# Cross attention's keys and values prepared during the receptance layer in front of it

### What is the reference?

```python
# receptance: 32 blocks of 256 tokens, each with the token before it
xr, xk = mu_r * x + (1 - mu_r) * x_prev, mu_k * x + (1 - mu_k) * x_prev
x = x + sigmoid(xr @ W_r) * (square(relu(xk @ W_k)) @ W_v)
# cross attention: keys and values are inputs of shape (1, 512, 128), the same for all 32 blocks
q = relu(xn @ Wq.T + bq)
k = relu(keys @ Wk.T + bk)
v = relu(values @ Wv.T + bv)
x = x + xn + softmax(q @ k.T / sqrt(8)) @ v    # per head
```

### Which lines change?

The preparation of the cross attention's keys and values moves into a class, CrossKeys, whose pieces are called at the end of steps -1 to 3 of the first receptance layer, one stage for each step, all in PSUM bank 7 (before: banks 0 to 3). Loads, write and stacking transfers are issued from that layer too. The split becomes a function outside the attention. The arithmetic is the same.

```diff
-    def layer(occasion, earlier, before):
+    def layer(occasion, earlier, before, aside=None):
...
                     m.then_inc(v_ps, 1)
+                if aside and isinstance(s, int):
+                    aside.pe(eng, s)
...
                     n.normalise_act(eng, s + 5, g + 5, v1, shift_done, g + 6)
+                if aside and isinstance(s, int):
+                    aside.act(eng, s)
...
                     n.variance(eng, g + 6, u)
+                if aside and isinstance(s, int):
+                    aside.dve(eng, s)
...
+                if aside and isinstance(s, int):
+                    aside.pool(eng, s)
...
+        def sp(eng):
+            before(eng)
+            aside.sp(eng)
...
+def split(pool, e, src, parts, left, done, count, last):
+    for c in range(PIECES):
+        now = src if c == 0 else left(c - 1)
+        if c:
+            pool.wait_ge(done, count + 2 * c)
+        alone(pool, e)
+        e.nc.gpsimd.tensor_copy(parts(c), now).then_inc(done if c + 1 < PIECES else last, 1)
+        if c + 1 < PIECES:
+            pool.wait_ge(done, count + 2 * c + 1)
+            e.nc.gpsimd.tensor_tensor(left(c), now, parts(c), ALU.subtract).then_inc(done, 1)
+class CrossKeys:
+    BANK = 7
+    FIRST = -1
+    def __init__(self, e, sem):
+        self.e = e
+        s = lambda name: sem("cross_" + name)
+        self.kv_in, self.kv_T, self.kv_copy, self.kv_ps = s("kv_in"), s("kv_T"), s("kv_copy"), s("kv_ps")
+        self.kv_k, self.kv_v, self.kv_part, self.kv_split = s("kv_k"), s("kv_v"), s("kv_part"), s("kv_split")
+        self.kv_wrote, self.kv_stacked = s("kv_wrote"), s("kv_stacked")
+    def pe(self, eng, s):
+        e = self.e
+        nc, bank, tiles = e.nc, e.bank[self.BANK], range(S_CROSS // P)
+        i = s - self.FIRST
+        if i in (0, 1):
+            eng.wait_ge(self.kv_in, 32)
+            after(eng, self.kv_copy, i)
+            for t in tiles:
+                m = nc.tensor.transpose(bank[:, t * P:(t + 1) * P], e.c_in[:, i, t, :], e.ident)
+            m.then_inc(self.kv_T, 1)
+        if i == 2:
+            eng.wait_ge(self.kv_copy, 2)
+            nc.tensor.matmul(bank[:, :], e.wT[:, W_CK, :], e.c_T[:, 0, :], start=True, stop=True).then_inc(self.kv_ps, 1)
+        if i == 3:
+            eng.wait_ge(self.kv_k, 1)
+            for t in tiles:
+                m = nc.tensor.matmul(bank[:, t * P:(t + 1) * P], e.c_T[:, 1, t * P:(t + 1) * P], e.wT[:, W_CV, :], start=True, stop=True)
+            m.then_inc(self.kv_ps, 1)
+    def act(self, eng, s):
+        e = self.e
+        i = s - self.FIRST
+        if i in (0, 1):
+            eng.wait_ge(self.kv_T, i + 1)
+            e.nc.scalar.activation(e.c_T[:, i, :], e.bank[self.BANK][:, :], ACT.Copy).then_inc(self.kv_copy, 1)
+        if i == 2:
+            eng.wait_ge(self.kv_ps, 1)
+            e.nc.scalar.activation(e.c_k[:, :], e.bank[self.BANK][:, :], ACT.Relu, bias=e.bias_col[:, C_CK:C_CK + 1]).then_inc(self.kv_k, 1)
+    def dve(self, eng, s):
+        e = self.e
+        if s - self.FIRST == 4:
+            tiles = S_CROSS // P
+            eng.wait_ge(self.kv_ps, 2)
+            src = e.bank[self.BANK][:, :].rearrange("p (t d) -> p t d", d=P)
+            bias = e.bias_row[:, R_CV:R_CV + P].unsqueeze(1).to_broadcast([P, tiles, P])
+            e.nc.vector.tensor_tensor(e.c_v[:, :, :], src, bias, ALU.add).then_inc(self.kv_v, 1)
+            eng.wait_ge(self.kv_v, 1)
+            for t in range(tiles):
+                o = e.nc.vector.tensor_scalar(e.a_v_cross[:, t, :, 0:AD], e.c_v[:, t, :].rearrange("p (h d) -> p h d", d=AD), 0.0, None, ALU.max)
+            o.then_inc(self.kv_v, 1)
+    def pool(self, eng, s):
+        e = self.e
+        if s - self.FIRST == 4:
+            eng.wait_ge(self.kv_k, 1)
+            split(eng, e, e.c_k[:, :], lambda c: e.c_kpart[:, c, :], lambda c: e.c_left[:, c, :], self.kv_part, 0, self.kv_split)
+    def sp(self, eng):
+        e = self.e
+        for i, src in enumerate((e.keys, e.values)):
+            eng.dma_start(e.c_in[:, i, :, :], src.rearrange("b (t p) d -> p (b t) d", p=P)).then_inc(self.kv_in, 16)
+        eng.wait_ge(self.kv_split, 1)
+        eng.dma_start(e.bounce_kv.rearrange("c p t -> p c t"), e.c_kpart[:, :, :]).then_inc(self.kv_wrote, 16)
+        eng.wait_ge(self.kv_wrote, 16)
+        for r in range(PIECES):
+            for c in range(PIECES):
+                k0 = (r * PIECES + c) * AD
+                eng.dma_start(e.a_ks_cross[k0:k0 + AD, :, :].rearrange("d h t -> d (h t)"),
+                              e.bounce_kv[r].rearrange("(d h) t -> d (h t)", h=AH)).then_inc(self.kv_stacked, 16)
...
-        if cross:
-            eng.wait_ge(kv_in, 32)
-            for i in range(2):
-                for t in range(KT):
-                    m = nc.tensor.transpose(bank[i][:, t * P:(t + 1) * P], e.c_in[:, i, t, :], e.ident)
-                m.then_inc(kv_T, 1)
-            eng.wait_ge(kv_copy, 2)
-            nc.tensor.matmul(bank[2][:, :], wT[:, wk, :], e.c_T[:, 0, :], start=True, stop=True).then_inc(kv_ps, 1)
-            for t in range(KT):
-                m = nc.tensor.matmul(bank[3][:, t * P:(t + 1) * P], e.c_T[:, 1, t * P:(t + 1) * P], wT[:, wv, :], start=True, stop=True)
-            m.then_inc(kv_ps, 1)
...
-        if cross:
-            for i in range(2):
-                eng.wait_ge(kv_T, i + 1)
...
-        def new_values():
...
-            if cross and isinstance(s, int) and s == base - 4:
-                new_values()
...
-            if cross and isinstance(s, int) and s == base - 5:
-                eng.wait_ge(kv_k, 1)
...
-        if cross:
-            for i, src in enumerate((e.keys, e.values)):
...
+            elif kind == "R" and occasion == 0:
+                layer = forms[kind](occasion, earlier, before, CrossKeys(e, sem))
```

More of the change, by code:

```diff
@@ L943, in body @@
                     nc.gpsimd.tensor_tensor(x, x, e.r_g[:, u, :].rearrange("p (j d) -> p j d", j=J), ALU.add).then_inc(res_done, 1)
+                if aside and isinstance(s, int):
+                    aside.pool(eng, s)
             steps(eng, *PIPE, body)
-        return Layer(pe=pe, act=act, dve=dve, pool=pool, res_done=res_done, count=base + NB)
+        def sp(eng):
+            before(eng)
+            aside.sp(eng)
+        return Layer(pe=pe, act=act, dve=dve, pool=pool, sp=sp if aside else None, res_done=res_done, count=base + NB)
     return layer
@@ L1010, in attention @@
         added = S("added")
-        kv_in, kv_T, kv_copy, kv_ps = S("kv_in"), S("kv_T"), S("kv_copy"), S("kv_ps")
-        kv_k, kv_v, kv_part, kv_split, kv_wrote, kv_stacked = S("kv_k"), S("kv_v"), S("kv_part"), S("kv_split"), S("kv_wrote"), S("kv_stacked")
+        kv_k, kv_v, kv_stacked = S("kv_k"), S("kv_v"), S("kv_stacked")
     SQ, ST, PV_BANK, Q_BANK, T_BANK = (0, 1, 6), 2, 4, 5, 7
@@ L1051, in attention @@
     PIPE = (base - 5, base + NB + 1, *LOOPED, 4)
[L1053 to L1063, removed]
     def pe(eng):
@@ L1187, in act @@
         before(eng)
-        if cross:
-            for i in range(2):
-                eng.wait_ge(kv_T, i + 1)
-                nc.scalar.activation(e.c_T[:, i, :], bank[i][:, :], ACT.Copy).then_inc(kv_copy, 1)
-            eng.wait_ge(kv_ps, 1)
-            nc.scalar.activation(e.c_k[:, :], bank[2][:, :], ACT.Relu, bias=e.bias_col[:, C_CK:C_CK + 1]).then_inc(kv_k, 1)
         def body(s, par):
@@ L1333, in body @@
                 eng.wait_ge(mpart, count + 1)
-                split(eng, e.a_mneg[:, :], lambda c: e.a_mpart[:, v1, c, :], lambda c: e.a_mleft[:, c, :], mpart, count + 1, msplit)
+                split(eng, e, e.a_mneg[:, :], lambda c: e.a_mpart[:, v1, c, :], lambda c: e.a_mleft[:, c, :], mpart, count + 1, msplit)
             if live(s + 5):
@@ L1353, in body @@
                     after(eng, split_done, k)
-                    split(eng, e.a_qk[:, u, i, :], lambda c: e.a_part[:, u, i, c, :], lambda c: e.a_left[:, c, :], part, k * N_STEP, split_done)
-            if cross and isinstance(s, int) and s == base - 5:
-                eng.wait_ge(kv_k, 1)
-                split(eng, e.c_k[:, :], lambda c: e.c_kpart[:, c, :], lambda c: e.c_left[:, c, :], kv_part, 0, kv_split)
+                    split(eng, e, e.a_qk[:, u, i, :], lambda c: e.a_part[:, u, i, c, :], lambda c: e.a_left[:, c, :], part, k * N_STEP, split_done)
             if live(s - 2) and not cross:
@@ L1715, in hybrid_kernel @@
         e.x_srow = take("x_srow", [NE, T])
+        assert cursor[0] >= after_p
         e.r_relu = take("r_relu", [P, 2, T])
```

### Where does the old version spend its time?

How to read it: one execution, slowest core, us unless ns; L and a number is a source line. 1 busy time by engine, 2 the same in 40 slices (tenths; PEclk the granted TensorE clock), 3 DMA queues, 4 the chain that set the end, 5 groups by cost and what they waited for, 6 DMA issues and landing times.

```text
span 4015.0 us, 94371 instructions
## 1 busy us (share of the span) xinstructions
PE 3756.2 (94%) x28272; PEld 2542.4 (63%) x28272; DVE 2971.7 (74%) x7803; ACT 2183.1 (54%) x4713; POOL 1544.1 (38%) x2997
## 2 busy tenths in 40 slices
PE   6999999799997999998999799999879999999998
PEld 4777777698884656556888655555563444444438
DVE  3777777588876888865888677788548888888855
ACT  4666666333322666664333156666643777777775
POOL 2344344365444555533444444444252122112106
PEclk8999999799996999988999889999986999999999
DMA  4111111122214444431222244444111111111101
GB/s 128 54 42 53 53 42 53 43 78 81 84 64 89 90 93 93 89 67 54 85 84 82 68 94 89 92 95 97 22 25 40 33 34 29 33 34 32 31 9 42
DMA packets 129908, 251.06 MB, mean 63 GB/s; under 512 B 25333, under 2 KB 105117, under 8 KB 105501
## 3 DMA queue, kind: packets, MB, share of 16 engines
q1 hardware_dynamic: 125380, 245.77, 23.8%
q10 hardware_dynamic: 4288, 2.24, 0.2%
HBM read 208.75 MB, written 39.19 MB: 62 GB/s over the span
## 4 chain that ended last, share of the span: by engine, by line
PE 57%; DMA 13%; DVE 4%; issue 3%; SPq 1%; ACT 1%; POOL 1%; DVEq 0%; ACTq 0%; POOLq 0%
PE bank L642 12%; PE bank L1109 10%; DMA bounce_m<-arena 9%; PE bank L1094 9%; PE bank L1077 6%; PE bank L653 6%; PE bank L1080 3%; DMA arena<-bounce_m 2%; PE bank L1154 2%; DVE arena L1274 1%; PE bank L1173 1%; DMA bounce<-arena 1%; SPq L1392 1%; PE bank L228 1%; PE bank L1142 1%
## 5 line engine op out<-in xcount | busy, mean ns | idle before, releaser
L1204 ACT ACTIVATE arena<-bank 128x512 f32<-128x512 f32 x2048 | 1155.4, 597 | 631.5 <-PE bank L1094 604.8
L1276 DVE TENSOR_REDUCE arena<-bank 128x2 f32<-128x512 f32 x1024 | 683.4, 681 | 254.5 <-PE bank L1080 238.9
L1094 PE MATMUL bank<-arena 75*128 75x256 bf16 x4096 | 798.7, 277 | 45.8 <-DMA arena<-bounce_m 39.6
L1274 DVE TENSOR_REDUCE arena<-bank 128x1 f32<-128x512 f32 x1024 | 663.8, 686 | 158.4 <-PE bank L1077 149.5
L1109 PE MATMUL bank<-arena 128*32 128x256 f32 x8192 | 659.4, 398 | 3.3 <-ACT arena L1212 2.8
L642 PE MATMUL bank<-arena,w 128*128 128x256 f32 x2304 | 567.2, 386 | 5.5 <-POOL arena L813 4.1
L1094 PEld LDWEIGHTS bank<-arena 75*128 75x128 bf16 x4096 | 387.7, 99 | 265.5 <-ACT arena L1204 59.1
L193 POOL TENSOR_TENSOR ln_rstd<-ln_var,neg_half 128x2 f32<-128x2 f32 x256 | 179.3, 700 | 800.3 <-DVE ln_var L188 796.9
L696 ACT ACTIVATE arena<-bank 128x512 f32<-128x512 f32 (+1 forms) x320 | 177.9, 556 | 564.1 <-PE bank L642 529.4
L642 PEld LDWEIGHTS bank<-arena,w 128*128 128x128 f32 x2304 | 416.1, 192 | 62.0 <-issue 7.9
L1080 PE MATMUL bank<-arena 72*128 72x256 bf16 x2048 | 416.6, 290 | 34.0 <-DMA arena<-bounce 27.9
(11 more groups left out here) (159 smaller groups left out, 5841.0 us busy)
## 6 DMA issues: line engine op xcount, KB each, us to landing
arena<-bounce_s SPq DMA_DIRECT2D x64, 1024.0 KB, 4.7
arena<-bounce SPq DMA_DIRECT2D x288, 192.0 KB
arena<-bounce SPq DMA_DIRECT2D x576, 64.0 KB
arena<-bounce_f SPq DMA_DIRECT2D x32, 1024.0 KB, 4.6
bounce<-arena SPq DMA_DIRECT2D x160, 192.0 KB, 2.1
x_res<-L_attn_a_x SPq DMA_DIRECT2D x4, 1024.0 KB, 9.8
out<-x_res SPq DMA_DIRECT2D x32, 128.0 KB, 1.7
bounce_m<-arena SPq DMA_DIRECT2D x96, 24.0 KB, 7.8
```

The costliest lines, as they stand in the source:

```text
L1094: x = nc.tensor.matmul(bank[ST + (h * UH + m) % 2][:, t * T:(t + 1) * T], kk, qs[0:STACK + M_ROWS, u4, h, :], start=True, stop=True)
L1204: nc.scalar.activation(weights[:, w0:w0 + 2, :].rearrange("p t q -> p (t q)"), bank[ST + (h * UH + m) % 2][:, :], ACT.Exp).then_inc(exp_do ...
L1274: o = nc.vector.tensor_reduce(e.a_max[:, u, h * J + m:h * J + m + 1], src[:, :], X, ALU.max)
L1276: o = nc.vector.tensor_reduce(e.a_max[:, u, h * J:(h + 1) * J], src[:, :].rearrange("p (t k) -> p t k", k=T), X, ALU.max)
```

### What were the times without the change?

| | before |
|---|---|
| time, median of 3 runs | 3998.08 us (3980.19 to 4007.1) |
| profiled execution | 4016.89 us |
| its span in the trace | 4015.0 us |
| TensorE matmul busy | 3756.2 us (94%) |
| VectorE busy | 2971.7 us (74%) |
| ScalarE busy | 2183.1 us (54%) |
| GpSimd busy | 1544.1 us (38%) |
| mean granted TensorE clock | 0.947 |

### Faster or slower?

Change in run time: -0.46%.

| | before | after |
|---|---|---|
| time, median of 20 runs each | 3998.93 us | 3981.41 us |
| lowest and highest | 3980.19 to 4018.97 us | 3959.79 to 3999.31 us |
| ratio after to before | | 0.9954, 95% interval 0.9939 to 0.9969 |
| span of the profiled execution | 4015.0 us | 3976.1 us |
| receptance layer, from the last residual add of the layer before to its own | 90.1 us | 97.5 us |

The change made the kernel faster by 17.5 us, with an interval of 12 to 24 us (0.0031 to 0.0061 of 3998.93).

The account below looks back on a forecast made before the run. It took the cross attention's start as a chain of small steps with nothing saturated, and the receptance layer as bound by TensorE. 25 us less 9 gave 16 us gained, so 3983 us, range 3965 to 3998.

Parts of the forecast that it names:

- a gain of 25 us at the start of the cross attention: From the receptance layer's last add to the first score matmul: about 16 us instead of 41.6, 25 us gained.
- a cost of 9 us in the receptance layer: In the receptance layer, bound by TensorE: about 6 us for three added groups plus 3 us for GpSimd's split.
- they cost nothing: Nine stacking transfers, moved beside the receptance layer: they run on a queue otherwise idle there and cost nothing.
- The reason given for the slow write: Start of cross attention: block 0's query write takes 15.84 us, waiting in the same queue behind nine stacking transfers.
- TensorE's groups: In the receptance layer: TensorE gets three more groups; the first took 1.94 us, so about 6 us together.
- The split's stall: In the receptance layer: GpSimd's 4.7 us split delays the squaring TensorE waits for; slack hides part, 3 us counted.
- The strongest way to the other side: Receptance layer: with one bank, TensorE's in-order stalls and added work eat 25 us and more; time near 4010 us.

### Why was the prediction right, and which of its sizes were not?

The prediction said 3983 us, faster by 16 us; measured were 3981.41, faster by 17.5 (12 to 24). Its two terms were a gain of 25 us at the start of the cross attention and a cost of 9 us in the receptance layer. The traces show 24.2 and 7.4. The gain came as forecast; one reason given for it was wrong, and the two parts of the cost were mis-sized in opposite directions.

**Main cause.** The nine stacking transfers of the keys used to run at the head of the cross attention, while the write of block 0's query pieces, on which the first score matmul waits, was issued right behind them and took 15.84 us. With only those nine and TensorE's wait for them left out of the kernel before, the write took 2.04 us and the first score matmul came 27.7 us after the receptance layer's last add instead of 41.6: 13.9 of the 24.2 us. The other 10.4 us are the load, the transposes, the projection of the keys and their split, which stood in one serial chain ahead of block 0's own split: the write was issued 19.7 us after the last add there, and 9.8 us after it in the changed kernel. In the changed kernel the nine run beside the receptance layer, which issues no transfers of its own. The changed kernel's busy times in stretches (us, busy time and instructions of each engine, granted clock, DMA share, GB/s) show it:

```profile
core 0: us, PE busy (x) PEld busy (x) DVE busy (x) ACT busy (x) POOL busy (x), PEclk, DMA share, GB/s
...
2892.50:2897.00 4.50, 4.44 (x20) 3.99 (x21) 2.23 (x10) 0.95 (x3) 3.07 (x5) 0.62 0.60 146
...
2897.10:2905.00 7.90, 7.90 (x59) 7.60 (x58) 4.79 (x21) 5.49 (x18) 5.77 (x10) 1.00 0.55 66
2905.00:2912.00 7.00, 7.00 (x52) 6.70 (x52) 4.62 (x19) 4.58 (x15) 5.63 (x9) 1.00 0.46 56
2912.00:2916.00 4.00, 4.00 (x30) 3.80 (x29) 2.42 (x13) 3.20 (x10) 2.84 (x6) 1.00 0.00 0
```

The transfers keep the DMA engines about half busy until 2912 us (0.55, 0.46, then 0.00), while TensorE stays fully busy at a granted clock of 1.00. Hidden there, they cost nothing, as the prediction had it: with the nine put back into the cross attention, the receptance layer took 97.4 us, and with them beside it 97.5.

**The gain, 25 us forecast.** Right to 1 us, and by its own chain: the first score matmul was expected about 16 us after the receptance layer's last add and came after 17.3.

**The reason given for the slow write, "in the same queue".** The prediction read the write as waiting behind the nine because one queue held both. This step was wrong in its mechanism. With the nine issued from ScalarE's queue and the write in SyncE's, the write still took 16.81 us. The nine kept the DMA engines about half busy, and of the write's 400 packets 200 passed at once while the rest waited, though the nine were in another queue. For this change it made no difference, since the transfers left the stretch altogether; whoever had only changed the queue would have gained nothing (41.6 us in both). The Trainium skill, in "DMA: Bandwidth & Descriptors", says under "Issuing engines are not separate DMA queues" that transfers started by any engine run on the same 16 DMA engines and interleave; the run agrees that the issuing engine makes no difference (16.81 against 15.84 us), while of interleaving it shows little: of the write's 200 waiting packets none passed in 4 us and 48 in the next 7. The same page of the Trainium skill, under "Why a DMA increments its semaphore by 16 and not by 1", says that a copy uses the largest number of engines up to 16 that divides the slowest dimension of both sides. The nine write 8 partitions each, which by that is 8 engines of 16; the half share in the rows above agrees, and so do the 200 packets of 400.

**TensorE's groups, 6 us forecast.** Twice too dear. The forecast priced each of three groups at 1.94 us, which the transposes of keys and values took where TensorE had just been idle (granted clock 0.61 from 2973.3 to 2988.2 us in the kernel before). In the chain of waits of the changed kernel they are (start, us, what):

```profile
2872.16 0.68 PE bank L1006 x4
...
2874.86 0.48 PE bank L882 x4
2875.34 0.44 PE bank L1006 x4
...
2877.80 0.48 PE bank L882 x4
2878.28 0.86 PE bank L1010 x2
...
2881.17 0.47 PE bank L882 x4
2881.64 0.89 PE bank L1014 x8
...
2892.56 0.89 PE bank L882 x4
...
2897.03 0.47 PE bank L882 x4
...
2899.52 0.48 PE bank L882 x4
```

The transposes (L1006) and the projections (L1010, L1014) take 0.68, 0.44, 0.86 and 0.89 us, together 2.9 us. L882 is the group of matmuls that ends each step of the receptance layer.

**The split's stall, 3 us forecast.** Under-sized: it was 5.0 us. TensorE waits 3.00 us for the squaring behind the split. Then it runs at a granted clock of 0.62 for 4.5 us (the first stretch above), and the step after the wait takes 4.47 us (2892.56 to 2897.03, from one L882 to the next) instead of the usual 2.5: 2.0 us more. With the split left out of the changed kernel the layer was 5.9 us shorter, 91.6 us in place of 97.5, and had no such wait. The 0.9 us beyond these 5.0 lie ahead of the split, mostly at the layer's start, where TensorE's clock rose earlier in that execution (a granted clock of 0.61 in its first 3.9 us of work, against 0.50 in the first 4.5 us of the changed kernel).

Groups and stall make 7.9 us; the layer's 7.4 has about 0.5 us of the same kind at its start, where the clock rose that much sooner than in the kernel before (0.85 in the 1.4 us behind the first 4.5, against 0.72). So the sum of 9 came close because 6 was too much and 3 too little: that was luck.

**The strongest way to the other side.** Stalls in the receptance layer that eat the whole gain did not come. TensorE had one wait more than before, the 3.00 us behind GpSimd. The single PSUM bank and the in-order waits for loads and ScalarE added none: the steps with a group in them lasted 2.94 and 3.37 us (from one L882 to the next, above), the usual 2.5 and the group's own 0.44 and 0.86.

### What carries over to other kernels?

Preparation that does not depend on the layer before belongs beside a layer that leaves the needed engine free, and here that engine was the DMA: look first at what the bulk transfers hold up, since that was more than half of the gain. Size moved work by the clock and the slack of its new place, not by the rows of the old one: TensorE's groups got cheaper by moving (5.9 us before, 2.9 after), and GpSimd's split became the dearest part because TensorE stood behind it. A single wait of 3 us on TensorE cost 5 us here, 3.0 standing and 2.0 slow.

### What did the runs show of the hardware that was not expected?

Another issuing queue gave a small transfer no way past a bulk one: a write that takes 2.04 us alone took 15.84 us behind nine transfers of 128 KB in one queue and 16.81 us beside them in another. Half of its packets (200 of 400) passed at once, which fits nine transfers that sit on only half of the DMA engines.

After a wait of 3.00 us TensorE's clock fell. The granted clock was 1.00 before and during the wait, 0.62 on the mean over the next 4.5 us, between the levels of 1.2 and 2.4 GHz, and 1.00 again after that; a pair of matmuls that otherwise takes 0.60 us took 1.21. With the split left out, the wait and the slow step were both gone. The Trainium skill, in "TensorE: Matmul & The Clock Gate", section "What's actually happening", puts it as throttled by default and released by activity; the fall from 1.00 to 0.62 behind the wait and the return to 1.00 under work agree.
